# Rows for a scatter by transposing transfers instead of TensorE, and two shared units' weights prepared one block earlier

## The edit

The feed-forward block no longer transposes on TensorE: SyncE issues eight transposing transfers, each from one of the eight 128 x 2048 slices of `hT` into 128 columns of all 16 tiles of `rows`, two at a time between the weight loads of units 2 to 5. The scatter waits for all eight. The raw weights of shared unit 1 are loaded in the attention block too, beside those of unit 0, and both are split there. The gate product of unit 0 for the first sequence is issued at the end of the attention block, after the logits of tile 14, into a PSUM bank that both blocks share; the up product follows the last logits in the next block. The ranks come right behind the products of unit 1.

```diff
+    def gate_or_up(self, pe, wide, m, first):
+        i = 0
+        for k in range(KT):
+            for a, c in PASSES:
+                a0 = (k * 2 + m) * P
+                ins = pe.matmul(self.pair[m][:], self.wp[0][:, a, a0:a0 + P], wide[:, c, k, 0:first],
+                                start=(i == 0), stop=(i == 11))
+                i += 1
+        return ins
...
+            def load_second_unit():
+                sp.wait_ge(s["q_mm"], H * B)
+                sp.dma_start(router.raw[1], router.w13s_d[1:2].rearrange("a p n -> (a p) n")).then_inc(s["c_in"], 16)
...
                     load_gate_weights()
+                    load_second_unit()
...
-                act.wait_ge(s["c_in"], 48)
+                act.wait_ge(s["c_in"], 64)
                 act.activation(router.id16, ident[:], ACT.Copy)
                 act.activation(router.gw[:, HI], router.graw, ACT.Copy, scale=SW).then_inc(s["w_hi"], 1)
-                act.activation(router.wp[:, HI], router.raw, ACT.Copy, scale=SW).then_inc(s["w_hi"], 1)
+                for i in range(2):
+                    act.activation(router.wp[i][:, HI], router.raw[i], ACT.Copy, scale=SW).then_inc(s["w_hi"], 1)
...
             router_tiles(range(11, NT - 1))
+            pe.wait_ge(s["ln_aff"], KT * (LNS - 1) + 1)
+            router.gate_or_up(pe, wide, 0, NB)
...
-            load_shared(0, 0, 0)
-            load_shared(0, 1, 1)
-            with sp.Fori(2, J - 1, 2) as j:
+            def back(a, ks):
+
+                for k in ks:
+                    c = (a * KT + k) * P
+                    sp.dma_start(rows[:, :, c:c + P], hT[:, a, k, :], transpose=True).then_inc(s["back_in"], 16)
+
+            load2(0, 0, 0)
+            load2(0, 1, 1)
+            load13(0, 2, 0)
+            back(HI, range(2))
+            load2(0, 2, 0)
+            load13(0, 3, 1)
+            back(HI, range(2, 4))
+            load2(0, 3, 1)
+            load13(0, 4, 0)
+            back(LO, range(2))
+            load2(0, 4, 0)
+            load13(0, 5, 1)
+            back(LO, range(2, 4))
+            load2(0, 5, 1)
+            with sp.Fori(6, J - 1, 2) as j:
...
-            pool.wait_ge(s["back_a"], NT // 2)
-            pool.wait_ge(s["back_d"], NT // 2)
             pool.wait_ge(s["pos_ok"], 1)
+            pool.wait_ge(s["back_in"], 16 * 2 * KT)
...
-            act.sem_inc(s["w13_hi"])
+            for i in range(2):
+                act.sem_inc(s["w13_hi"])
             router_exp()
-            shared13(0, 1, 1)
-            back(0)
-            back(1)
             unit(0, 0, 0)
             take_ranks()
-            back(2)
-            back(3)
...
             router_logits()
             router_top()
-            back(0)
-            back(1)
-            shared13(0, 1, 1)
             unit(0, 0, 0)
-            back(2)
-            back(3)
...
-            def back(b):
-
-                for n in range(TT * b, TT * (b + 1)):
-                    if n >= 3:
-                        pe.wait_ge(s["back_a" if n % 2 else "back_d"], (n - 3) // 2 + 1)
-                    for a in range(2):
-                        for k in range(KT):
-                            ins = pe.transpose(BB[n % 3][:].bitcast(F16)[:, (a * KT + k) * P:(a * KT + k + 1) * P],
-                                               hT[:, a, k, n * P:(n + 1) * P], id16[:])
-                    ins.then_inc(s["back_mm"], 1)
-
...
             router.logits(pe, hT, NT - 1).then_inc(s["rt_mm"], 1)
-            gate_up(0, 0, 0)
-            back(0)
-            back(1)
+            pe.sem_inc(s["g_mm"])
+            router.gate_or_up(pe, hT, 1, NB).then_inc(s["u_mm"], 1)
             gate_up(0, 1, 1)
             ranks()
-            back(2)
-            back(3)
-            pe.wait_ge(s["back_a"], NT // 2)
-            pe.wait_ge(s["back_d"], NT // 2)
```

More of the change, by code:

```diff
@@ L60, with __init__ @@
 class Router:
-    def __init__(self, small, early, mid, gate_d, w13s_d):
-        self.small, self.early, self.bank = small, early, mid
+    def __init__(self, small, halves, mid, pair, gate_d, w13s_d):
+        self.small, self.halves, self.bank, self.pair = small, halves, mid, pair
         self.gate_d, self.w13s_d = gate_d, w13s_d
@@ L71, in __init__ @@
         half = KT * S
-        self.raw = early[:, 0:half].bitcast(F32)
-        self.wp = early[:, half:2 * half].rearrange("p (a n) -> p a n", a=2)
+        self.raw = [a[:, 0:half].bitcast(F32) for a in halves]
+        self.wp = [a[:, half:2 * half].rearrange("p (a n) -> p a n", a=2) for a in halves]
+    def gate_or_up(self, pe, wide, m, first):
[7 more added lines that the diff above has]
+        return ins
     def logits(self, pe, wide, n):
@@ L118, in attention_block @@
         oT = sb("oT", [P, 2, H, S], F16)
-        hT = [router.early[:].rearrange("p (a k s) -> p a k s", a=2, k=KT), sb("hT", [P, 2, KT, S], F16)[:]]
+        hT = [a[:].rearrange("p (a k s) -> p a k s", a=2, k=KT) for a in router.halves]
         kiT = sb("kiT", [P, 2, S], F16)
@@ L160, in attention_block @@
         PJ = [pb("PJ0"), pb("PJ1")]
-        LG = [pb("LG0"), pb("LG1")]
+        LG = router.pair
         SC = [router.bank, pb("SC1")]
@@ L380, in load_first_unit @@
                 sp.wait_ge(s["q_mm"], H * (B - 1))
-                sp.dma_start(router.raw, router.w13s_d[0:1].rearrange("a p n -> (a p) n")).then_inc(s["c_in"], 16)
+                sp.dma_start(router.raw[0], router.w13s_d[0:1].rearrange("a p n -> (a p) n")).then_inc(s["c_in"], 16)
+            def load_second_unit():
+                sp.wait_ge(s["q_mm"], H * B)
+                sp.dma_start(router.raw[1], router.w13s_d[1:2].rearrange("a p n -> (a p) n")).then_inc(s["c_in"], 16)
             def last_transposes(h, u):
@@ L790, in router_lo @@
             def router_lo():
-                for raw_, dst in ((router.graw, router.gw), (router.raw, router.wp)):
-                    i = NCH + (dst is router.wp)
+                for i, (raw_, dst) in enumerate(((router.graw, router.gw), (router.raw[0], router.wp[0]), (router.raw[1], router.wp[1])), NCH):
                     dve.wait_ge(s["w_hi"], i + 1)
@@ L1094, in router_tiles @@
                     if n == 0:
-                        pe.wait_ge(s["w_lo"], NCH + 2)
+                        pe.wait_ge(s["w_lo"], NCH + 3)
                         pe.wait_ge(s["wo_t"], TT * (B - 1) + 1)
@@ L1336, in ffn_block @@
         gk = tiles[:].bitcast(F32).rearrange("p (u k d) -> p u k d", u=2, k=TOPE)
-        yb = sb("yb", [P, 2, 2, D], F32)
+        yb = router.halves[1][:].bitcast(F32).rearrange("p (u s d) -> p u s d", u=2, s=2)
         sg = sb("sg", [P, 2, NB], F32)
@@ L1343, in ffn_block @@
         rhp = sb("rhp", [P, 2, 2, CT, STEP], F16)
-        xt = router.early[:].bitcast(F32).rearrange("p (t d) -> p t d", t=TT)
+        xt = router.halves[0][:].bitcast(F32).rearrange("p (t d) -> p t d", t=TT)
         gbB = sb("gbB", [P, 2, D], F32)
@@ L1382, in ffn_block @@
         pslot = sb("pslot", [P, 2, TOPE], U32)
-        bk = [ctx.enter_context(nc.psum_tensor(f"fb{i}", [P, 512], F32)) for i in range(7)]
-        bk.insert(4, router.bank)
+        own = [ctx.enter_context(nc.psum_tensor(f"fb{i}", [P, 512], F32)) for i in range(5)]
+        bk = [router.pair[0], own[0], router.pair[1], own[1], router.bank] + own[2:5]
         GB, UB, YB = bk[0:2], bk[2:4], bk[4:8]
-        RB, BB, KB = bk[4], bk[5:8], bk[4]
+        RB, KB = bk[4], bk[4]
         XB = [b[:].bitcast(F16) for b in bk[0:2]]
@@ L1392, in ffn_block @@
         names = """const_ok rt_mm rt_lg rt_exp rt_ok
-            back_mm back_a back_d rank_mm rank_ok pos_ok widx_ok racc_ok w13_hi w13_lo w2_hi w2_lo g_mm u_mm silu_ok h_ok h_hi h_lo dn_mm
+            back_in rank_mm rank_ok pos_ok widx_ok racc_ok w13_hi w13_lo w2_hi w2_lo g_mm u_mm silu_ok h_ok h_hi h_lo dn_mm
             sh_ev xT_mm xt_a xt_d hr_mm hr_silu hr_ok hr_hi hr_lo yr_mm yr_a yr_d dchain pcopy pseen comb fin_t fin_x fin_ok late_mm""".split()
@@ L1465, in _, with load13, load2, load_shared @@
         def _(sp):
-            def load_shared(b, j, u):
+            def load13(b, j, u):
                 q, slot = QB[b] + j, (QB[b] + u) % 2
                 W(sp, s["w13_lo"], q - 1)
-                if not (b == 0 and at(j, 0)):
-                    sp.dma_start(raw13[:, slot, 0:KT * 2 * P], w13s_d[bass.ds(j, 1)].rearrange("a p n -> (a p) n")).then_inc(s13_in[slot], 16)
+                sp.dma_start(raw13[:, slot, 0:KT * 2 * P], w13s_d[bass.ds(j, 1)].rearrange("a p n -> (a p) n")).then_inc(s13_in[slot], 16)
+            def load2(b, j, u):
+                q, slot = QB[b] + j, (QB[b] + u) % 2
                 W(sp, s["w2_lo"], q - 1)
                 sp.dma_start(raw2[:, slot, 0:D], w2s_d[bass.ds(j, 1)].rearrange("a p n -> (a p) n")).then_inc(s2_in[slot], 16)
-            load_shared(0, 0, 0)
-            load_shared(0, 1, 1)
-            with sp.Fori(2, J - 1, 2) as j:
+            def load_shared(b, j, u):
+                load13(b, j, u)
+                load2(b, j, u)
```

(22 more changed lines are left out.)

## What the kernel has to compute

```python
def _L0_ffn_ref(hidden_states, gate_w, sgate_w, w13, w2, shared_gate_up_w, shared_down_w):
    x = hidden_states.reshape(-1, H)
    shared = _silu_and_mul(x @ shared_gate_up_w.T) @ shared_down_w.T
    shared = shared * jax.nn.sigmoid(x @ sgate_w.T)
    routing_weights = jax.nn.softmax(x @ gate_w.T, axis=-1)
    topk_w, topk_ids = jax.lax.top_k(routing_weights, TOP_K)
    def body(acc, ew):                      # for each of 16 experts
        w13_e, w2_e, e = ew
        coef = jnp.sum(jnp.where(topk_ids == e, topk_w, 0.0), axis=-1)
        return acc + (_silu_and_mul(x @ w13_e.T) @ w2_e.T) * coef[:, None], None
    sparse_out, _ = jax.lax.scan(body, init, (w13, w2, jnp.arange(E)))
    return shared + sparse_out
...
x = x + ga * attention(layernorm(x) * (1 + ca) + sa)
x = x + gb * feed_forward(layernorm(x) * (1 + cb) + sb)
```

## The kernel as it stood

| what | value |
|---|---|
| median of three runs | 1897.91 us (1896.53 to 1900.18) |
| the profiled execution: its own time / its span | 1900.02 us / 1898.3 us |
| TensorE matmul busy over the span | 1799.6 us (95%) |
| TensorE busy from 1005 to 1032 us; granted clock there | 23.11 us of 27.00; 0.88 |
| TensorE busy from 1032 to 1200 us; granted clock there | 164.12 us of 168.00; 1.00 |
| share of the DMA engines from 1005 to 1032 us, from 1032 to 1200 us | 0.27, 0.66 |
| matmuls of the transposes back (L2009) | first at 1013.6, last at 1030.9 us |
| scatter (L1557) | 64 issues, first at 1055.9, last at 1140.5 us |
| expert stage | from about 1200 to 1640 us |

### Its profile

How to read it: one execution, slowest core, us unless ns; L and a number is a source line. 1 busy time by engine, 2 the same in 40 slices (tenths; PEclk the granted TensorE clock), 3 DMA queues, 4 the chain that set the end, 5 groups by cost and what they waited for, 6 DMA issues and landing times. The chain is left out here.

```text
span 1898.3 us, 40409 instructions
## 1 busy us (share of the span) xinstructions
PE 1799.6 (95%) x13328; PEld 1102.3 (58%) x13328; DVE 1396.4 (74%) x3026; ACT 1019.9 (54%) x2043; POOL 387.3 (20%) x610
## 2 busy tenths in 40 slices
PE   6987999999999999999898999999999999999998
PEld 3434555555554555545545444787878778784443
DVE  4878887877777787888746554677777777777986
ACT  4635766257660766548635333556656656654332
POOL 0000000000000000001100572333332333323750
PEclk8998999999999999999899999999999999999999
DMA  9941433133331323326512785688778788867984
GB/s 344 397 141 28 101 66 60 54 81 56 69 78 44 63 56 69 86 67 119 97 40 90 243 293 188 215 286 284 288 276 295 277 281 283 288 232 237 312 273 137
DMA packets 260621, 327.17 MB, mean 172 GB/s; under 512 B 177576, under 2 KB 179112, under 8 KB 253360
## 3 DMA queue, kind: packets, MB, share of 16 engines
q1 hardware_dynamic: 236464, 185.47, 34.1%
q0 software_dynamic: 24064, 140.52, 20.6%
HBM read 216.87 MB, written 67.13 MB: 150 GB/s over the span
## 5 line engine op out<-in xcount | busy, mean ns | idle before, releaser
L2101 PE MATMUL fb<-tiles,wp 128*128 128x256 f16 (+1 forms) x2304 | 226.3, 255 | 12.8 <-DVE rhf L1901 10.9
L1825 DVE SCALAR_TENSOR_TENSOR wp<-raw,wp 128x2816 f16<-128x2816 f32 (+1 forms) x91 | 201.9, 2219 | 43.5 <-ACT wp L1620 43.5
L455 POOL TENSOR_SCALAR erec<-erec 128x1 f32<-128x1 f32 x256 | 53.1, 207 | 884.0 <-DVE erec L895 883.5
L2036 PE MATMUL fb<-wide,wp 128*128 128x512 f16 x1032 | 229.8, 379 | 2.5 <-DVE wp L1825 2.5
L2101 PEld LDWEIGHTS fb<-tiles,wp 128*128 128x128 f16 x2304 | 192.1, 98 | 40.9 <-DVE rhf L1901 18.2
L617 ACT ACTIVATE probs<-probs,nmx 128x512 f32<-128x512 f32 (+3 forms) x256 | 140.6, 550 | 87.8 <-DVE nmx L911 87.6
L2036 PEld LDWEIGHTS fb<-wide,wp 128*128 128x128 f16 x1032 | 100.8, 98 | 124.2 <-DVE wp L1825 2.1
L1620 ACT ACTIVATE wp<-raw 128x2816 f16<-128x2816 f32 (+1 forms) x91 | 166.6, 1831 | 4.9 <-DMA raw<-in_w13s 4.8
L2117 PE MATMUL fb<-wp,rhp 128*128 128x512 f16 (+3 forms) x864 | 163.8, 343 | 0.4 <-DVE wp L1830 0.4
L1677 ACT ACTIVATE rhp<-rhf 128x256 f16<-128x256 f32 (+1 forms) x144 | 54.9, 381 | 193.3 <-DVE rhf L1901 190.2
L1830 DVE SCALAR_TENSOR_TENSOR wp<-raw,wp 128x1536 f16<-128x1536 f32 (+1 forms) x92 | 114.5, 1245 | 49.2 <-ACT wp L1625 49.0
(11 more groups left out here) (300 smaller groups left out, 3434.8 us busy)
## 6 DMA issues: line engine op xcount, KB each, us to landing
raw<-in_w13s SPq DMA_DIRECT2D x43, 512.0 KB, 5.2
sorted_scratch<-zrow SPq DMA_DIRECT2D x20, 1024.0 KB, 13.3
tiles<-sorted_scratch SPq DMA_DIRECT2D x32, 512.0 KB, 4.1
expert_scratch<-yb SPq DMA_DIRECT2D x32, 512.0 KB, 3.5
raw<-in_w2s SPq DMA_DIRECT2D x44, 256.0 KB, 3.3
xt<-in_x SPq DMA_DIRECT2D x20, 256.0 KB, 4.2
oT<-in_wqi SPq DMA_DIRECT2D x4, 1024.0 KB, 7.8
wo<-in_wmod SPq DMA_DIRECT2D x4, 1024.0 KB, 10.9
```

What stands on the lines that cost most here:

```text
L1825: dve.scalar_tensor_tensor(out=wp13[:, slot, LO, 0:width], in0=raw13[:, slot, 0:width], scalar=SW, in1=wp13[:, slot, HI, 0:width], op0=ALU ...
L2036: ins = pe.matmul(bank[slot][:], w, hT[:, c, k, blk(b)], start=(i == 0), stop=(i == 11))
L2101: ins = pe.matmul(HB[ct][0:m, g, 0:w], wp13[:, u, a, a0:a0 + m], xT[:, u, c * KT + k, 0:w], start=(n == 0), stop=(n == 11))
```

## Timing with the edit

Run time went down by 0.78%.

The changed kernel took 1882.66 us (median of four runs, 1880.45 to 1886.01) against 1897.22 us for the kernel before on the same chip (1896.51 to 1900.18). The ratio is 0.9922, with a 95% interval from 0.9903 to 0.9940: the kernel is 11 to 18 us faster.

What follows compares the result with a forecast made beforehand. TensorE was taken as the bound where the change acts. The first down product 11 us earlier, less 1 to 3 us for waits on weights, gave a forecast of 1889 us, range 1884 to 1899.

Steps and rivals of the forecast that it cites:

- The path: From the last logits to the first down product: that product would start near 1020.5 us instead of 1031.97, 11 us gained.
- The reading that the chain before ran almost wholly on TensorE: Where the change acts, TensorE was taken as the bound, with the chain of waits almost wholly on it.
- The later end of the attention block: The gate product's twelve matmuls at half clock, about 5 us, would hold that block's end back some 3 us.
- The allowance for waits on weights: In the shared units, 1 to 3 us for waits on weights, whose loads share a queue with the transposing transfers.
- The price of a transfer: A transposing transfer of 512 KB should need about 5 us to land, and a pair 7 to 9.
- the way in which the change could have been slower: Transfer pairs take 13 us or more; TensorE waits about 5 us in four units; time near 1907 us; slower: 0.14.
- The scatter: Before the expert stage the scatter had some 55 us to spare, so the earlier first down product should last.

## Afterwards

### Why the prediction was wrong in size and right in direction

The main cause of the gain is that TensorE's transposes back to rows, and their copies on ScalarE and VectorE, left the chain of waits. With only that exchanged for transposing transfers the kernel took 1884.79 us against 1898.98 us (ratio 0.9931), and the first down product came 10.0 us earlier, counted from the end of the logits of tile 14. What the transposes and what their copies held up was not separated. With only the early weights and the early gate product it came 0.3 us earlier. Both together give 13.2 us, since only then do the products of unit 1 lie under VectorE's choice of experts.

**The path, right up to its last wait.** The prediction had the first down product start near 1020.5 us in the old profile's time, 17.2 us behind the end of tile 14's logits. It came 15.4 us behind it. The order of work between, and the 3.5 us of VectorE and ScalarE behind the choice of experts, were as foretold (3.24 us). But what released the down product last was not unit 0's activations, which VectorE had ready at 1013.22 us. It was ScalarE's copy of the ranks, done at 1013.73, which stood behind a 1.04 us split of later weights in ScalarE's order. The reading that the chain before ran almost wholly on TensorE was too strong: 6.9 of the 26.1 us from the last logits to the first down product were copies and a split on ScalarE and VectorE.

**The later end of the attention block, too dear.** It was put at 3 us, with the gate product's twelve matmuls taking 5 us at the half clock. They took 3.89: their weight loads went out 0.43 us apart up to 1000.75 us, and then at the full pace. The delay was 2.0 us (4.04 us to the last logits, 2.06 before). The Trainium skill's page "TensorE: Matmul & The Clock Gate", section "Wait — 56ns, not 53.3ns?", has 426.7 ns from start to start for 512 columns at 1.2 GHz and 215.7 at 2.4. The trace agrees: 0.43 us in the slow part, 5.18 us for 24, or 216 ns, in the fast one.

**The allowance for waits on weights, wrong.** This is the step that failed most. The prediction set 1 to 3 us aside for TensorE waiting on weight loads behind the transposing transfers, and TensorE waited for no weights: its one wait from 1004 to 1060 us was 1.65 us for the copy of the ranks. The price of a transfer was well put (about 5 us to land, measured 5.3), but not what it leads to: a round of two transfers and two loads was issued in 7.6 to 8.4 us and TensorE uses 7.77 us for a unit (the prediction counted 7.9), with loads running two units ahead. That the room was small is shown by the run with every transfer issued twice: it took 1897.82 us, and lost 17.0 us in the shared units. So the way in which the change could have been slower, pairs of transfers that take 13 us beside the loads, was a real one; its price was foretold as 20 us, four waits of 5 us, and measured 17, three long waits and matmuls at a lower clock behind two of them.

**A loss that was not foreseen.** The first down products took 4.44 us (1013.87 to 1018.31), not 2.59 as in the units behind, at a mean granted clock of 0.62 of 2.4 GHz. TensorE had done only the ranks' small matmuls and then nothing for 1.65 us. In the kernel with only the transposes exchanged it waited 0.6 us at this place and the same products took 2.75 us at a granted clock of 1.00; with every transfer issued twice it waited 1.64 us and they took 4.27 at 0.60. This is the 1.7 us by which the stretch from the first down product to the expert stage grew.

**The sum.** Forecast were 11 us earlier less 1 to 3 of waits, 8.9 us at the point (1889 us against 1897.9). In the profiles it is 13.2 earlier, less 1.7 at the low clock, plus 1.1 in the expert stage and behind it, which nothing here explains: 12.7. Of the 3.8 us by which this beats the forecast, about 2 are the waits that did not come and about 2 the shorter path, half of it at the end of the attention block; the other two terms nearly cancel. The median of the runs moved by 14.6, with an interval from 11 to 18 that holds the 12.7; whether the 1.9 us between are more than scatter is open. The range ended at 1884 us, only 2.5 us below what the sum gives without any wait (1897.9 less 11.5), while runs of the unchanged kernel alone spread over 8.8 us, and the common point lay between 996.5 and 1003.3 us over six profiles. That this part did not come from the new places of the buffers is shown by the kernel with them alone (ratio 1.0009).

**The scatter, right.** It was to have 55 us to spare. Its issues run from 1038.8 to 1124.1 us, and TensorE begins the experts at 1181 us.

### What to carry to other kernels

When a piece of work leaves a chain, look for what was hidden beside it: here VectorE's choice of experts lay under TensorE's products and came out as the next bound, so a second change, the early weights and gate product, which alone moved the first down product by 0.3 us, moved it by 3.2 us on top. Little of that shows in the time, as 1.7 us went to the low clock behind it: the medians lie 2.1 us apart (1882.66 against 1884.79), within their scatter. Price transfers against the pace of the stage that they share a queue with (a round of 7.6 to 8.4 us against 7.77 us of matmuls), and find the edge by doubling them. Compare two profiles from the last point up to which both keep the same pace, not from the start of the span: here 4.9 us of the difference lay ahead of it.

### What the runs showed of the hardware

Issuing a transposing transfer of 512 KB from one on-chip buffer to another held SyncE's queue for 3.40 us (median of eight, 2.15 to 4.81), while a plain load of the same size held it for 0.42 to 0.44; from issue to landing it took 5.3 us (4.3 to 6.9). Those of 320 KB in the attention block, where the share of the DMA engines was 0.35 (500 to 960 us), held it for 1.43 us (median of 96) and landed in 3.5. With each of the 512 KB transfers issued twice, a round of four and two loads took 12.6 to 14.4 us in the queue at a DMA share of 1.06, so the weight loads behind them went out later. The Trainium skill's page "DMA: Bandwidth & Descriptors", section "Issuing engines are not separate DMA queues", calls the time to initiate a DMA "usually small relative to the DMA itself". For the plain loads the trace agrees (0.44 us of 4.4 to landing); for the transposing ones it was well over half (3.40 of 5.3), and the measurement decides. How much of the 3.40 us is the issue itself and how much is waiting for full DMA engines was not separated.
